# Linear attention and ternary FFN on eight cores: the order of three small steps of VectorE and ScalarE inside the loop over pairs

**Trace summary.** One profiled execution on the slowest core, in us unless ns is written; L12 is line 12 of the kernel. 1 busy time (PEld: TensorE's weight loads), 2 busy tenths in 40 slices (PEclk: granted clock), 3 DMA queues, 4 the chain that ended last, 5 costly groups with the idle time before them and its releaser, 6 DMA issues.

```text
span 387.5 us, 5688 instructions; the slowest of 8 cores (385.4 to 387.5 us)
## 1 busy us (share of the span) xinstructions
PE 374.9 (97%) x2072; PEld 240.6 (62%) x2072; DVE 301.2 (78%) x437; ACT 248.1 (64%) x420; POOL 73.3 (19%) x110
## 2 busy tenths in 40 slices
PE   8999998899999999999999999999998999999992
PEld 8886543344444444444445678889887888888552
DVE  2848998669999896899888678997888867565565
ACT  4669999988798988778589546353312565556300
POOL 1069514223414213154002000000002100000001
PEclk9999999999999999999999999999999999999998
DMA  7989408421757827044081840342000000000002
GB/s 188 303 228 311 163 8 250 150 85 54 215 142 240 218 52 220 2 123 147 2 268 46 231 137 27 108 137 82 1 2 1 2 2 0 2 2 0 2 27 82
DMA packets 12412, 41.26 MB, mean 106 GB/s; under 512 B 1376, under 2 KB 1632, under 8 KB 12256
## 3 DMA queue, kind: packets, MB, share of 16 engines
q1 hardware_dynamic: 12240, 40.83, 35.0%
q10 hardware_dynamic: 144, 0.07, 0.1%
HBM read 39.85 MB, written 1.05 MB: 106 GB/s over the span
## 4 chain that ended last, share of the span: by engine, by line
PE 67%; DVE 13%; ACT 10%; issue 7%; DMA 2%; POOL 1%; POOLq 0%; ACTq 0%; DVEq 0%
PE work L559 28%; PE state L559 14%; PE work L868 6%; PE state L868 5%; PE state L907 3%; PE work L579 3%; PE state L579 3%; ACT t L999 2%; PE work L907 2%; DMA stage_c<-w_ffn 2%; ACT rows L1065 1%; PE state L722 1%; ACT magnitudes L1107 1%; PE state L818 1%; DVE code_sum L1476 1%
## 5 line engine op out<-in xcount | busy, mean ns | idle before, releaser
L559 PE MATMUL state<-kv_parts 128*128 128x512 f16 x336 | 78.9, 380 | 1.2 <-ACT t L999 0.7
L559 PEld LDWEIGHTS state<-kv_parts 128*128 128x128 f16 x336 | 31.8, 98 | 39.8 <-DVE kv_parts L1349 1.8
L1349 DVE SCALAR_TENSOR_TENSOR kv_parts<-t,factors,kv_parts 128x512 f16<-128x512 f32 x56 | 46.8, 845 | 9.7 <-ACT kv_parts L1025 5.6
L559 PE MATMUL work<-w_t,x_odd 128*128 128x512 f16 x144 | 34.0, 380 | 1.2 <-ACT of_p L1058 1.2
L1040 ACT ACTIVATE t<-t,rest 128x512 f32<-128x512 f32 x33 | 23.7, 719 | 14.6 <-DVE t L1437 14.2
L1047 ACT ACTIVATE kv_parts<-t,factors 128x512 f16<-128x512 f32 x44 | 31.6, 719 | 1.1
L559 PE MATMUL work<-w_t,x_even 128*128 128x512 f16 x120 | 28.4, 380 | 1.0 <-ACT of_p L1058 1.0
L559 PEld LDWEIGHTS work<-w_t,x_odd 128*128 128x128 f16 x144 | 13.9, 98 | 18.6 <-ACT of_p L1058 1.6
L559 PE MATMUL work<-w_pairs,x_odd 128*128 128x512 f16 x108 | 25.3, 380 | 0.0
L907 PE MATMUL state<-codes,hT 128*128 128x512 fp8e4 (+2 forms) x128 | 23.9, 326 | 0.0
L1437 DVE TENSOR_TENSOR t<-work,of_p_p 128x512 f32<-128x512 f32 x22 | 15.1, 689 | 10.9 <-ACT of_p_p L1058 10.9
(11 more groups left out here) (220 smaller groups left out, 844.4 us busy)
## 6 DMA issues: line engine op xcount, KB each, us to landing
rows<-x_rows SPq DMA_DIRECT2D x14, 512.0 KB, 7.6
x_raw<-x_pairs SPq DMA_DIRECT2D x12, 512.0 KB, 8.4
stage_r<-w_ffn SPq DMA_DIRECT2D x10, 512.0 KB, 7.8
stage_e<-w_ffn SPq DMA_DIRECT2D x8, 512.0 KB, 5.6
stage_s<-w_ffn SPq DMA_DIRECT2D x8, 512.0 KB, 6.3
stage_c<-w_ffn SPq DMA_DIRECT2D x8, 512.0 KB, 3.6
late<-w_late SPq DMA_DIRECT2D x6, 512.0 KB, 5.8
raw_vk<-w_vk SPq DMA_DIRECT2D x8, 256.0 KB, 7.6
```

Source lines behind the costliest of these rows:

```text
L559: mm = pe.matmul(dst, lhs(a), rhs(b), start=start and n == 0, stop=stop and n == 2, skip_group_check=True)
L1349: dve.scalar_tensor_tensor(out=parts_of(use, 1), in0=slot32(use), scalar=factor(OF_KV), in1=parts_of(use, 0), op0=ALU.mult, op1=ALU.subtra ...
```

**Timings so far.**

- timed runs: 389.53 and 411.13 us, median 400.33
- profiled execution: its own time: 389.2 us
- profiled execution: span of the slowest core: 387.5 us (all cores 385.4 to 387.5)
- granted TensorE clock, cores: 0.994 to 0.997
- TensorE busy: 374.9 us, 97% of the span
- VectorE busy: 301.2 us, 78%
- ScalarE busy: 248.1 us, 64%
- GpSimd busy: 73.3 us, 19%
- HBM traffic over the span: 106 GB/s

**Computes.**

```python
xn = rms_norm(x)                                 # x: 4096 x 512
q, k, v = silu(xn @ Wq.T), silu(xn @ Wk.T), silu(xn @ Wv.T)
g = sigmoid(xn @ Wg.T)
# causal linear attention: kv = kv + k.T @ v, block by block; o = q @ kv (+ the masked own block)
x = layernorm(x + (o * g) @ Wp.T)
# FFN with ternary weights: scale = mean(|W|) + 1e-8; W -> clip(round(W / scale), -1, 1) * scale
hidden = silu(x @ wu.T) * (x @ wg.T)             # 2048 wide
return layernorm(x + hidden @ wd.T)
```

**Modification.** Three orders are changed; no work is added or left out. On ScalarE the copy of product six in pair two goes in front of the squares (as in pair one before). On VectorE, at the head of each pair from the second on, the low part of the earlier pair's V_A goes in front of the adding up of its K_B. The sums of the first and second FFN matrix, which closed pairs two and seven, are made at the head of pairs three and eight, behind that low part and in front of K_B's adding up; the third stays behind the loop.

```diff
@@ ScalarE
             silu_of(q, K_A)
             high_of(q, K_A)
-            if q == 1:
+            if q < 3:
                 keep(q, "P6", of_p6)
             if q + 2 < PAIRS:
                 square_x(q + 2)
             if q == PAIRS - 1:
                 for t in range(TT // 2):
                     square_own(t)
-            if q > 1:
+            if q >= 3:
                 keep(q, "P6", of_p6)
             if q + 1 < PAIRS:
                 split_x(q + 1)
@@ VectorE
         for q in range(1, PAIRS):
             if q > 1:
+                low_part(quarters(q - 1)[V_A])
+                for m in SUMMED_IN:
+                    if SUMMED_IN[m] + 1 == q:
+                        sum_of_mat(m)
                 add_up(q - 1, K_B)
-                low_part(quarters(q - 1)[V_A])
             add_up(q, K_A)
             if q > 1:
                 low_part(quarters(q - 1)[K_B])
@@
             low_part(quarters(q)[V_B])
-            for m in SUMMED_IN:
-                if SUMMED_IN[m] == q:
-                    sum_of_mat(m)
+        sum_of_mat(MATS - 1)
         low_late(XO + 1)
         add_up(PAIRS - 1, K_B)
         low_part(quarters(PAIRS - 1)[V_A])
```

**Forecast.** TensorE, busy 97% of the span, was taken as the bound, with the VectorE-ScalarE loop already as slow. Plus 2.4, minus 1.0 and minus 0.4 gave plus 1.0 on 389.5: 390.5 us, between 387.5 and 393.5.

**Effect.** New time over old: 1.0041, so close to no change.

| | before | after |
|---|---|---|
| timed runs, median | 389.52 us | 391.22 us |
| ratio after/before | | 1.0041, 95% interval 1.0029 to 1.0053 |
| span of the slowest core in the profiled execution | 387.5 us | 389.5 us (all cores 387.6 to 389.5) |
| TensorE busy | 374.9 us, 97% | 375.2 us, 96% |
| VectorE busy | 301.2 us, 78% | 303.0 us, 78% |

The change costs 0.41% of 389.5 us, 1.6 us (1.1 to 2.1).

What follows compares the result with a forecast made beforehand.

Steps and rivals of the forecast that it cites:

- The main cause: VectorE, pair heads: low V_A moved in front fills no idle time, so K_B comes about 0.65 us later.
- the loop from K_B to K_B: VectorE and ScalarE, pair five: 14.71 us against TensorE's 14.45; at about 15.35 it would set the pace.
- the wait for K_A: VectorE, pair heads: 2.01 us from K_B's adding up to K_A's, 0.67 idle, growing by about 0.65.
- 1.0 us for the stall in pair two: TensorE, pair two: product six copied first is ready before TensorE wants it, ending 0.99 us idle: minus about 1.0.
- 0.6 us for the later pairs: Later pairs: 0.6 us more loss from the slower loop of VectorE and ScalarE.
- plus 2.4: Pairs: the slower loop costs three times 0.9, and 0.6 in later ones, less 0.9 slack in pair four.
- the short waits: TensorE, start of pairs: low V_A ready 0.6 us earlier removes the state products' waits, minus 0.4 us in all.
- The term for the slow pairs: Pairs with many sums and codes: three at 0.9 us loss each, less 0.9 of slack in pair four.

**Why the prediction was right in its direction and wrong in two terms.**

The forecast was 390.5 us, 1.0 above 389.5; measured were 391.22 us, and 1.6 (1.1 to 2.1) above by the ratio. The measured time lies in the range of 387.5 to 393.5, and the direction was right, but the forecast loss was only some 60% of the measured one.

**The main cause, as forecast.** The kernel is slower because the low part of V_A no longer fills idle time of VectorE behind the adding up of K_B, but stands in front of it and delays it. VectorE's and ScalarE's instructions go in program order. K_B's adding up releases ScalarE's SiLU and its copy of product one, and only then can K_A be added up, 2.0 us later in both kernels. Before, 0.6 of them were used and 0.67 idle; after, 1.33 are idle, and K_B with all that it releases comes some 0.66 us later. With the old order of just these two instructions put back at eight of the ten heads, and all else of the change left in, TensorE's way through the pairs was 2.62 us shorter (146.62 us against 149.24) and the kernel faster than the one before the change. The Trainium skill, "PSUM — Partial Sum Buffer", section "Engine vs sequencer instructions", says of ScalarE, VectorE and GpSimd that their "queues are strict FIFO". By that rule an instruction cannot step into a gap that lies ahead of or behind its place, and the trace agrees: the 1.33 us stay empty at every head from pair three on.

**The pace of the pairs: the number right, the path another.** The prediction had the loop from K_B to K_B at about 15.35 us in the pairs with many sums and codes, against 14.71 before, and named the wait for K_A as its link. It was 15.37 in pairs five and six, and TensorE's state products stood just as far apart; it stalled there for 0.62 us each on the copy of product six. But in these two pairs the wait for K_A did not set the pace. ScalarE works without a pause from the SiLU of K_B through its sum of weight magnitudes, the SiLU of K_A and the copy of product six to the split of x, and VectorE waits 0.64 us for that split in both kernels, 7.47 us behind K_B in both. What grew is the rest of the loop, 7.24 to 7.90 us, by the low part of V_A that now stands in it. The number came out since the low part had filled idle time on either path. With product one copied ahead of the SiLU of K_B, so that K_A waited for nothing, these two pairs still took 15.0 us. In pairs four, nine and ten, where the wait for K_A was VectorE's only longer one, the same move brought them from 14.65, 14.46 and 14.64 us to 14.37, 14.36 and 14.24.

**The first step that failed: 1.0 us for the stall in pair two.** The prediction took the 0.99 us of idle time of TensorE in front of product six's follower as 1.0 us of time, and this in the same sum in which it let VectorE and ScalarE set the pace. The stall did go, but the lead that TensorE gained was worth little, as what it does next hangs on the same two engines. With ScalarE's copy moved alone, TensorE stood idle for 0.80 us at the next pair's head instead, for a low part behind a sum of weight magnitudes that had not moved, and the pairs took 0.40 us less in all. With VectorE's new order the copy was worth 0.39 as well (149.63 us without it, 149.24 with it). In the changed kernel pair two is even 1.36 us shorter, and pairs three to six give 2.17 back. The term should have been 0.4.

The Trainium skill, "Perfetto Trace Analysis", section "Optimization Strategies", advises to optimize the engines that hold up the critical path where TensorE idles. The trace agrees that ScalarE's copy was what it waited for, by 0.99 us; what the runs add is that 0.6 of these came back as a wait for VectorE at the next head.

**The second step that failed: 0.6 us for the later pairs.** For VectorE's order the prediction had plus 2.4 less 0.4 for the short waits, 2.0 us; with this order alone the pairs took 2.38 more. That the two are so near is partly luck, as its terms missed in opposite directions. The term for the slow pairs was about right: three at 0.9 less 0.9 of slack in pair four, 1.8 us, and pairs four, five and six lost 0.10, 0.92 and 0.67, 1.69 in all. The short waits of TensorE for the low part of V_A were worth more than 0.4: pairs two, three, seven and eight, which ended with one, were 0.96 us shorter together. And in the later pairs it had 0.6, while pairs nine, ten and eleven lost 0.10, 0.41 and 1.14, together 1.65. The last of these was not read from the trace: behind pair eleven TensorE goes on with the core's own tokens, whose low part VectorE had finished just in time before. Timelines of VectorE and TensorE of the kernel before, behind the last pair:

```profile
211.71 1.23 DVE L1327 TENSOR_TENSOR x_own<-late,x_own 128x1024 fp32r<-128x1024 f32 x1
```

```profile
212.99 3.06 PE L559 MATMUL work<-x_own,w_kv 128*128 128x512 f32 x12
```

and of the kernel after (core 7):

```profile
214.38 1.23 DVE L1327 TENSOR_TENSOR x_own<-late,x_own 128x1024 fp32r<-128x1024 f32 x1
```

```profile
215.66 3.03 PE L559 MATMUL work<-x_own,w_kv 128*128 128x512 f32 x12 [0.74 <-DVE x_own L1327]
```

Before, the low part ended at 212.94 and the products began at 212.99 without idle time; it had next to no slack, so the delay went through: TensorE idled for 0.74 us there after the change. Together the misses are 0.6 too much gain for the copy and 0.4 too little cost for the order (1.05 in the later pairs, less 0.56 in the short waits and 0.11 in pairs four to six); that is the 1.0 us between the 2.0 that the traces show and the 1.0 forecast.

**What stays open.** Timed, the change costs 1.6 us, by the traces of the pairs 2.0; 2.0 lies inside the interval of the first (1.1 to 2.1), and the cores of one execution reach the head of pair two up to 1.6 us apart. Why pair eleven lost more than the 0.74 us of its last wait was not followed up. That ScalarE's chain behind K_B holds pairs five and six is read from the traces; no run took a sum of pieces out of those pairs to test it.

**What to carry to other kernels.**

When TensorE is busy nearly throughout and two other engines hand work to each other once per step, measure the distance from one of their instructions to the same one a step later. If it is as long as TensorE's step, a stall of TensorE that goes away gives only a lead, which the next wait takes back, while an instruction that leaves a gap of that loop can lengthen every step in which the loop is the slower. And an instruction that stands between two waits on another engine may be free where it is: before it is moved up for the one that wants its result, look whether it filled idle time that stays empty without it, and whether anything behind the loop was only just in time.

**What was not expected of the hardware.**

The distances between state products repeat to within 0.07 us over the eight cores, and agree between executions: pair four took 14.36 to 14.37 us in every core of the kernel before, and the same in the four undisturbed cores traced of the kernel with ScalarE's part alone. So a trace told parts of the change apart by 0.4 us, 0.1% of the time. Nothing else of the hardware was unexpected.
